# A pre-activated binary convolution and an involution: odd depthwise sums of the first tile in tap slots, parameter rows on three queues, squares and signs in pieces, joined mirror copies, the last sum on TensorE

### Which function is being tuned?

```python
def _gn(v, G=32, eps=1e-05):          # mean and variance over 2 channels x 56 x 56
    ...
def _L0_conv_ref(x, ...):
    residual = x
    h = jnp.sign(jnp.sign(x))
    h = depthwise_3x3(h, jnp.sign(dw_weight))       # 64 groups, padding 1
    h = _bn(_prelu(h, prelu1_a), ...)
    h = jnp.einsum('bchw,oc->bohw', jnp.sign(h), jnp.sign(pw_weight))
    h = _bn(_prelu(h, prelu2_a), ...)
    return h + residual
def _L1_conv_ref(x, W, b):                          # involution, K = 3
    filters = jnp.einsum('bchw,oc->bohw', x, W) + b[None, :, None, None]
    ...                                             # 9 filters for each channel and pixel
    return jnp.sum(patches * filters, axis=-1)

x = x + _L0_conv_ref(_gn(x), ...)
x = x + _L1_conv_ref(_gn(x), W, b)
```

### What was edited?

- Tile 0's depthwise jobs 1 and 3 sum into a slot of `tap_ps`, not into `dw_ps`.
- The ten parameter rows are loaded by three queues (SyncE 1, GpSimd 3, ScalarE 6), not two. Depthwise waits for its diagonals (`diag_ready`); the small matmul behind the constants moves to the first pointwise.
- Tile 1's squares are taken in four pieces between tile 0's jobs; its signs in two pieces, the first ahead of tile 0's second norm.
- The mirror copies of two quarters go out as one DMA.
- In the last tile no quarter takes the GpSimd way of the odd quarters. Planes 0 to 5 of the last quarter are added in `dw_ps` by float32 matmuls with the identity; VectorE adds plane 6 and then the paired plane 7.
- The mean's add on ScalarE stands two units later; some places in the courses move.

```diff
...
         def on_pool(g):
-            return g % 2 == 1
+            return g % 2 == 1 and g < (TILES - 1) * QUARTERS
+        def pooled(g):
+            return sum(on_pool(n) for n in range(g + 1))
+        def kept(g):
+            return g + 1 - pooled(g)
...
+        def in_ring(t, j):
+            return t.first and j % 2 == 1
+        def dw_banks(t, j):
+            return tap_ps[:, slots["dw", j][0], :, :] if in_ring(t, j) else dw_ps[:, :, :]
         def slots_in_turn():
...
             for g in units:
+                for t, j in jobs(g, AB_DELAY):
+                    if in_ring(t, j):
+                        freed["dw", j] = len(freed)
                 for t, j in jobs(g, X1_DELAY):
...
             for g in units:
-                uses = [("tap", g) for _ in taps(g)] + [("job", t.count(JOBS, j)) for t, j in jobs(g, PW_DELAY)]
+                uses = [("dw", j) for t, j in jobs(g, 0) if in_ring(t, j)] + [("tap", g) for _ in taps(g)] + [("job", t.count(JOBS, j)) for t, j in jobs(g, PW_DELAY)]
                 for use in uses:
...
-        def row(eng, n, v):
+        def row(eng, n, v, landed=rows_in):
             eng.dma_start(prm_rows[n:n + 1, :].rearrange("o (s c) -> o s c", s=2),
-                          v.rearrange("(o c) -> o c", o=1).unsqueeze(1).broadcast_to([1, 2, C])).then_inc(rows_in, 16)
+                          v.rearrange("(o c) -> o c", o=1).unsqueeze(1).broadcast_to([1, 2, C])).then_inc(landed, 16)
...
         def _(sp):
-            for n, v in ((1, gam1), (4, var1), (9, var2)):
-                row(sp, n, v)
+            row(sp, 4, var1)
             sp.dma_start(dw_raw, dw.rearrange("c a i j -> c (a i j)").unsqueeze(0).broadcast_to([2, C, KK])).then_inc(signed_in, 16)
...
                 if t.last and qq == QUARTERS - 1:
-                    sp.wait_ge(last_summed, 4)
+                    sp.wait_ge(last_summed, 2)
                 else:
...
                     own, other = slice(side * C, side * C + C), slice(P - C - side * C, P - side * C)
-                    for qq in range(half * 2, half * 2 + 2):
-                        first = (2 * qq + side) * ROWS + 1
-                        sp.dma_start(mirror[own, t.par, qq, :, :], q[other, t.par, first:first + ROWS, :]).then_inc(mirrored[half], 16)
+                    of_quarters = q[other, t.par, 1:1 + H, :].rearrange("p (q s r) w -> p q s r w", s=2, r=ROWS)
+                    sp.dma_start(mirror[own, t.par, 2 * half:2 * half + 2, :, :],
+                                 of_quarters[:, 2 * half:2 * half + 2, side, :, :]).then_inc(mirrored[half], 16)
...
             pool.memset(pw_block[:], 0.0).then_inc(half_ready, 1)
+            for n, v in ((0, a1), (7, bet2), (8, mu2)):
+                row(pool, n, v, rows_too)
             pool.wait_ge(pool_set, 3)
...
                 else:
-                    pool.wait_ge(paired, g // 2 + 1)
+                    pool.wait_ge(paired, kept(g))
                     pool.tensor_tensor(pr[6], pr[6], pr[7], ALU.add).then_inc(summed67, 1)
...
                 if on_pool(g):
-                    pool.wait_ge(summed67_first, g // 2 + 1)
-                    pool.wait_ge(mean_added, g // 2 + 1)
+                    pool.wait_ge(summed67_first, pooled(g))
+                    pool.wait_ge(mean_added, pooled(g))
                     pool.tensor_tensor(pr[6], pr[6], pr[8], ALU.add).then_inc(summed67, 1)
...
             pe.wait_ge(ident32_ready, 1)
-            pe.wait_ge(rows_in, 16 * 10)
+            pe.wait_ge(rows_in, 16 * 7)
+            pe.wait_ge(rows_too, 16 * 3)
             pe.matmul(tap_ps[:, 0, 0, 0:10], prm_rows[:], ident_f32[0:10, 0:10], start=True, stop=True).then_inc(prm_turned, 1)
...
             pe.matmul(tap_ps[:, 2, 0, P:2 * P], pw_block[:], ident_sg[:], start=True, stop=True).then_inc(pw_turned, 1)
-            pe.wait_ge(pwk_ready, 1)
-            pe.matmul(tap_ps[:, 2, 1, 0:1], pw_k[:], minus_k_terms[:], start=True, stop=True).then_inc(k_ready, 1)
...
                 was, n = before
-                if was == "job":
+                if was == "dw":
+                    pe.wait_ge(ab_done, n + 1)
+                elif was == "job":
                     pe.wait_ge(x1_done, n + 1)
                 elif n % KK == PAIR_K and not on_pool(n // KK):
-                    pe.wait_ge(paired, n // KK // 2 + 1)
+                    pe.wait_ge(paired, kept(n // KK))
                 else:
...
                     if u == half * UNITS // 2:
-                        pe.wait_ge(mirrored[half], t.count(64, 64))
+                        pe.wait_ge(mirrored[half], t.count(32, 32))
                 for out_side in range(2):
...
+            def add_to_last(k):
+                g = TILES * QUARTERS - 1
+                pe.wait_ge(ab_done, TILES * JOBS)
+                pe.wait_ge(prod_done, KK * g + k + 1)
+                for half in range(2):
+                    mm = pe.matmul(dw_ps[:, half, 0:CH], ident_f32[:], prod[:, g % BUFS, k, half * CH:half * CH + CH],
+                                   start=(k == 0), stop=(k == PAIR_K - 3))
+                if k == PAIR_K - 3:
+                    mm.then_inc(last_added, 1)
             def depthwise(t, j, taps):
-                if t.first and taps.start == 0:
-                    pe.wait_ge(signs_part, j + 1)
+                if t.n < 2 and taps.start == 0:
+                    pe.wait_ge(signs_part, j + 1 if t.first else 5 + j // 2)
+                    if t.n == 1 and j == 0:
+                        pe.wait_ge(w_copied, 1)
                 elif j == 0 and taps.start == 0:
-                    pe.wait_ge(signs_done, t.count(1, 1))
-                    if t.n == 1:
-                        pe.wait_ge(w_copied, 1)
+                    pe.wait_ge(signs_done, t.count(1, -1))
+                banks = dw_banks(t, j)
                 if taps.start == 0:
-                    wait(pe, ab_done, t.count(JOBS, j))
+                    if in_ring(t, j):
+                        wait_slot("dw", j)
+                    else:
+                        wait(pe, ab_done, j - 1 if t.first else t.count(JOBS, j))
                 for k in taps:
...
                             first = (2 * j + chunk) * ROWS + dy
-                            mm = pe.matmul(rows3(dw_ps[to, image, 0:CH]), dw_diag[own, k, own],
+                            mm = pe.matmul(rows3(banks[to, image, 0:CH]), dw_diag[own, k, own],
                                            signs[own, t.par, first:first + ROWS, dx:dx + WD],
...
                 if t.first and j == 0:
+                    pe.wait_ge(pwk_ready, 1)
+                    pe.matmul(tap_ps[:, 2, 1, 0:1], pw_k[:], minus_k_terms[:], start=True, stop=True).then_inc(k_ready, 1)
                     pe.wait_ge(consts_ready, 1)
...
+            pe.wait_ge(diag_ready, 1)
             for g in units:
...
                     unit(t, u)
+                    if t.last and u in ADD_TO_LAST:
+                        for k in ADD_TO_LAST[u]:
+                            add_to_last(k)
                 for part in range(3):
...
-            for n, v in ((0, a1), (2, bet1), (3, mu1), (5, a2), (6, gam2), (7, bet2), (8, mu2)):
+            for n, v in ((9, var2), (5, a2), (1, gam1), (3, mu1), (2, bet1), (6, gam2)):
                 row(nc.scalar, n, v)
...
                     act.wait_ge(signs_set, 1)
-                acts(ab[:, j % 2, 0, :, :], dw_ps[:, :, 0:CH], ACT.Sign, scale=c_(A_SC), bias=c_(A_BI))
-                acts(ab[:, j % 2, 1, :, :], dw_ps[:, :, 0:CH], ACT.Sign, scale=c_(B_SC), bias=c_(B_BI)).then_inc(ab_done, 1)
+                banks = dw_banks(t, j)
+                acts(ab[:, j % 2, 0, :, :], banks[:, :, 0:CH], ACT.Sign, scale=c_(A_SC), bias=c_(A_BI))
+                acts(ab[:, j % 2, 1, :, :], banks[:, :, 0:CH], ACT.Sign, scale=c_(B_SC), bias=c_(B_BI)).then_inc(ab_done, 1)
...
+            def signs_second(a, z):
+                acts(signs[:, 1, 1 + a:1 + z, 1:1 + WD], rows3(xb[:, 1, :])[:, a:z, :], ACT.Sign,
+                     bias=s_(Tile(1), NM0)).then_inc(signs_part, 1)
             def sign0(t):
...
                 act.wait_ge(nm0_done, t.count(1, 1))
+                if t.n == 1:
+                    signs_second(0, 30)
+                    return
                 wait(act, dw_ready, t.count(JOBS, -JOBS))
...
                                     bias=s_(t, NM0)).then_inc(signs_part, 1)
-                    acts(s_(t, SUM0_B), s_(t, SUM0_B), ACT.Copy).then_inc(signs_done, 1)
                     return
...
                         q_half(t, half)
+                if once("signs_rest", g):
+                    signs_second(30, H)
                 for t in tiles("inverse", g, 1):
...
+            def square_piece(t, n):
+                piece = centred[:, n * QP:(n + 1) * QP]
+                then(v.tensor_scalar(piece, xb[:, t.x_slot, n * QP:(n + 1) * QP], s_(t, NM0), None, ALU.add))
+                v.scalar_tensor_tensor(piece, piece, 1.0, piece, ALU.mult, ALU.mult,
```

(87 more changed lines are left out.)

### Where does the old version spend its time?

One profiled execution on the slowest core, in us unless ns is written; L12 is line 12 of the kernel. 1 busy time (PEld: TensorE's weight loads), 2 busy tenths in 40 slices (PEclk: granted clock), 3 DMA queues, 4 the chain that ended last, 5 costly groups with the idle time before them and its releaser, 6 DMA issues.

```text
span 770.3 us, 18752 instructions
## 1 busy us (share of the span) xinstructions
PE 614.4 (80%) x7977; PEld 252.9 (33%) x7977; DVE 686.5 (89%) x988; ACT 491.7 (64%) x614; POOL 629.7 (82%) x421
## 2 busy tenths in 40 slices
PE   0628869888898989888898979888898988898880
PEld 0313324333342433343333423333333433332210
DVE  4346969999998989999998989999999989999998
ACT  5544877676857686776858586777868576725000
POOL 1030595989898898989899899989899899999996
PEclk9857999999999999999999999999999999999996
DMA  5206588898988889898988889898989887897982
GB/s 191 79 1 168 90 178 197 169 237 179 236 189 202 199 192 251 174 237 174 225 202 209 196 189 249 185 239 173 244 178 228 190 190 152 186 189 149 203 173 85
DMA packets 39683, 142.10 MB, mean 184 GB/s; under 512 B 4784, under 2 KB 12976, under 8 KB 37680
## 3 DMA queue, kind: packets, MB, share of 16 engines
q0 software_dynamic: 17136, 75.87, 53.6%
q1 hardware_dynamic: 22436, 65.04, 26.1%
q10 hardware_dynamic: 28, 0.00, 0.0%
HBM read 26.03 MB, written 25.69 MB: 67 GB/s over the span
## 4 chain that ended last, share of the span: by engine, by line
POOL 55%; DMA 19%; issue 9%; DVE 8%; ACT 4%; PE 4%; ACTq 1%; SPq 0%; POOLq 0%
DMA prod<-prod 18%; POOL prod L352 11%; POOL prod L346 11%; POOL ob L361 9%; POOL prod L319 6%; POOL prod L339 5%; POOL prod L331 4%; DVE prod L807 4%; POOL prod L328 4%; POOL st L306 2%; PE dw_ps L447 2%; ACT ab L497 1%; POOL st L304 1%; PE tap_ps L427 1%; ACT unused L497 1%
## 5 line engine op out<-in xcount | busy, mean ns | idle before, releaser
L427 PE MATMUL tap_ps<-q,w_t 64*64 64x392 f32 x2304 | 484.5, 509 | 51.8 <-DMA mirror<-q 20.4
L807 DVE SCALAR_TENSOR_TENSOR prod<-tap_ps,bias,q 128x784 f32<-128x784 f32 x480 | 474.6, 1026 | 35.4 <-PE tap_ps L427 32.9
L427 PE MATMUL tap_ps<-mirror,w_t 64*64 64x392 f32 x2304 | 478.2, 509 | 0.0
L427 PEld LDWEIGHTS tap_ps<-q,w_t 64*64 64x64 f32 x2304 | 149.3, 133 | 271.7 <-DVE prod L807 184.5
L497 ACT ACTIVATE ab<-dw_ps,col 128x784 bf16<-128x784 f32 x128 | 121.0, 995 | 97.7 <-PE dw_ps L447 97.7
L346 POOL TENSOR_TENSOR prod<-prod 128x784 f32<-128x784 f32 x63 | 135.4, 2150 | 9.1 <-DMA prod<-prod 9.1
L361 POOL TENSOR_TENSOR ob<-prod 128x784 f32<-128x784 f32 x63 | 142.2, 2258 | 0.2 <-POOL prod L352 0.2
L447 PE MATMUL dw_ps<-signs,dw_diag 64*64 64x392 bf16 x2304 | 134.8, 337 | 8.5 <-ACT ab L497 8.5
L427 PEld LDWEIGHTS tap_ps<-mirror,w_t 64*64 64x64 f32 x2304 | 136.2, 133 | 0.4 <-issue 0.4
L319 POOL DMA_DIRECT2D prod<-prod x63 | 80.5, 1278 | 65.1 <-DVE prod L807 64.8
L352 POOL TENSOR_TENSOR prod<-prod 128x784 f32<-128x784 f32 x63 | 132.9, 2110 | 0.0
(11 more groups left out here) (111 smaller groups left out, 443.5 us busy)
## 6 DMA issues: line engine op xcount, KB each, us to landing
prod<-prod POOLq DMA_DIRECT2D x63, 1176.0 KB, 10.6
out_dram<-ob SPq DMA_DIRECT2D x64, 392.0 KB, 7.6
xb<-in_x_dram SPq DMA_DIRECT2D x15, 1568.0 KB, 9.5
mirror<-q SPq DMA_DIRECT2D x128, 101.5 KB, 2.4
xb<-in_x_dram SPq DMA_DIRECT2D x2, 784.0 KB, 5.7
prod<-in_L_conv_W_dram SPq DMA_DIRECT2D x1, 288.0 KB
prm_rows<-in_L_conv_prelu_a_dram ACTq DMA_DIRECT2D x2, 0.5 KB
prm_rows<-in_L_conv_bn_var_dram SPq DMA_DIRECT2D x2, 0.5 KB
```

What stands on the lines that cost most here:

```text
L427: mm = pe.matmul(rows3(tap_ps[to, slot, side, 0:CH]), w_t[own, k, :], moving, start=True, stop=True)
L807: v.scalar_tensor_tensor(place.rearrange("p j (a b) -> p j a b", b=WD), psum.rearrange("p j (a b) -> p j a b", b=WD), s_(t, B4) if k == 4 ...
```

### What were the times without the change?

| | |
|---|---|
| time, median of 3 runs | 772.26 us (769.34 to 773.81) |
| the profiled execution's own time | 772.17 us |
| its span in the trace | 770.3 us |
| busy: PE, DVE, ACT, POOL | 614.4, 686.5, 491.7, 629.7 us |
| DVE and POOL busy from 500 to 600 us | 94.74 and 91.13 us |
| mean TensorE clock granted, of full speed | 0.959 |
| first depthwise matmul of tile 0 | 18.91 us |
| last `x1_sum` of tile 0 begins | 42.67 us |
| first half of tile 0's `q` begins (ACT) | 54.89 us |
| first tap matmuls begin | 60.87 us |
| last product's end, first wide add's begin (DVE) | 753.89, 753.91 us |
| last VectorE add begins | 766.53 us |

### Faster or slower?

Run time went down by 3.5%.

The changed kernel takes 745.19 us (median of 4 runs, 743.95 to 746.65) where the kernel before takes 773.0 us (now the median of 4 runs): the ratio is 0.965, with a 95% interval of 0.9613 to 0.9687. The profiled execution took 743.95 us, its span is 742.1 us, 28.2 us less than before.

The account below looks back on a forecast made before the run. VectorE (about 95% busy) and GpSimd (91%) were taken to bound the kernel between first and last product. Run-up 12, tail 6 and middle 1 us gave 19 off 772: 753 us, between 743 and 763.

Parts of the forecast that it names:

- the middle: Between the first product and the last: earlier mirror copies may give 1 us; almost nothing taken from VectorE or GpSimd.
- Run-up: Before the first product in tile 0: shortened by 12 us in all.
- The two depthwise buffers and the depthwise sums that no longer wait for the constants: Tile 0's depthwise jobs: up to 2.2 us off each of three handovers, some 3 us at job 0; 8 us counted.
- The two small GpSimd steps of tile 0's second variance: Before the first product: with tile 1's long VectorE squares done before these steps, 3.5 us won.
- The fewer issues ahead of the first tap: Before the first product: one or two mirror issues fewer, worth about 1 us.
- Tail: Behind the last product: shorter adds replace 13.6 us of wide and small adds; 6 us won.
- the last taps: At the kernel's end: held back 1 to 2 us by the float32 identity matmuls.
- The matmuls with the identity: At the kernel's end: 12 float32 matmuls at 0.5 to 0.7 us each, holding the end back 3 to 4 us.
- The way to slower: Odd quarters: GpSimd waits 0.95 us for ScalarE's later mean add in each of 30; 29 us back, 782 us; slower 0.04.

### Why was the prediction right, and where it was too small?

The way and the size of the forecast (753 us, 19 us won) were right; 27.8 us were won, so the sum was 9 us short, and most of that lies in one term, the middle. **The main cause of the measured outcome** is a run-up that is 14.1 us shorter: the first tap matmuls begin at 46.75 us, not at 60.87. With a single depthwise buffer for tile 0 alone they begin at 56.40, and with tile 1's squares in one piece alone at 52.95. The second cause is the joined mirror copies: with the copies split again and nothing else changed, the kernel took 757.49 us and lost 12.7 us of span.

- *Run-up, 12 us forecast.* It gave 14.1. The two depthwise buffers and the depthwise sums that no longer wait for the constants were put at 8 us; the last `x1_sum` of tile 0 begins 9.4 us sooner (33.29 for 42.67). Of that, 3.2 us are the earlier start of the first job's signs (18.88 for 22.05), and 5.9 the shorter way from there to the last job's signs (8.4 us for 14.3). With one buffer alone the kernel took 757.26 us. The two small GpSimd steps of tile 0's second variance took 1.83 and 3.64 us before, and the same two some 0.9 us together earlier in that run; the forecast took 3.5 us for that, though its own figures give 4.6, and 4.6 came. With the squares in one piece alone the steps took 1.83 and 3.63 us again. The fewer issues ahead of the first tap were put at 1 us; from the start of `q` to the first tap there are 5.83 us for 5.98, since one copy of two quarters lands later than one of a single quarter (3.25 us in the chain, not 2.25). The three terms add up to 12.5 us, not 12.
- *Tail, 6 us forecast.* It gave 6.4, less 1.0 for one more pair, so 5.4. Behind the last tap's product the path is 9.1 us shorter; the last taps are 2.7 us slower, where 1 to 2 were expected, since TensorE puts 1.51 us of adds behind each of three taps. The matmuls with the identity took 0.35 to 0.38 us each and not 0.5 to 0.7, so the last of them ended 1.4 us after the last pair (735.88 to 737.29) and held the end back by that, not by 3 to 4 us. No run changed the tail alone.
- *Middle, 1 us forecast: the step that failed.* The forecast said that the change takes almost nothing from VectorE and GpSimd between the first product and the last, and that the middle may give 1 us through earlier mirror copies. The middle gave 9.4: 3.8 at the border of tile 0 and tile 1, 5.6 behind it. With the joined copies alone the kernel before won 7.3 us there and took 763.32 us. The forecast looked at when a copy arrives, but of TensorE's waits between 100 and 700 us only 2.3 us, one wait, were ended by a copy. What mattered was the queue: eight issues held SyncE for some 6 to 7 us in each later tile, four for about 4. At the first border the last copies moved beside a fold, the DMA that adds three planes to three others, and not ahead of it; in the later tiles x's load was issued behind that DMA, and not ahead of it. The late fold held up GpSimd, its small steps for the next tile, ScalarE's signs, and TensorE's in-order program. Before, GpSimd waited 9.1 us for folds between 100 and 700 us, in ten tiles; now it waits 0.8. The page before put 18% of its chain on folds, which the forecast passed over; now it is 6%.
- *The way to slower* named ahead, the mean's add two units later, did not come: with that and the other steady places put back alone the kernel took 746.11 us, no different from 745.19.

That a load that is issued earlier makes the fold land earlier is read from the traces: in the eleven last tiles with a load, 15.1 us on average with the load 0.6 us behind the fold, 14.2 with the load 2.0 us ahead. It was not tried by moving the load alone. Why the joined copies are worth 12.7 us of span in the changed kernel and 8.5 in the kernel before stays open. When the run-up ends has a part in it: with one depthwise buffer and the copies joined, 3.7 us were lost behind the first tap as well, and GpSimd waited 3.7 us for folds, which took 14.6 us with the load as far ahead.

### What carries over to other kernels?

Count the issues on a DMA queue, and look at what stands behind them: a copy that comes in time can still push a large load beside another transfer that somebody does wait for. Where the chain of waits puts a large share on one DMA, ask what else is in flight when it is slow, tile by tile, before giving the middle of the kernel a gain of nothing. In a run-up, look at each engine's small steps as well as at the large ones: here two buffers for a handover, and no long VectorE operation beside a GpSimd step on the path, were worth most of what the run-up gave.

### What did the runs show of the hardware that was not expected?

- A GpSimd step on one element a partition took 3.63 us beside a VectorE operation of 3.42 us that reads SBUF for both inputs, and 0.56 us without it. The Trainium skill says so in "SBUF — State Buffer", section "Who interferes with whom": a VectorE instruction with two SBUF inputs contends with a GpSimd instruction that reads SBUF, the port pair that they share is an exclusive lock, and the order of issue decides who blocks. The trace agrees: VectorE had started 0.2 us earlier (42.40 and 42.61), and GpSimd ended 0.4 us after it. Another such step took 1.83 us beside a VectorE operation of 1.84 us that reads one tile and a scalar column, and 0.30 us without it.
- The same thing the other way round may be in the tail of before: the first wide add, 2,352 elements a partition, took 7.43 us beside GpSimd's adds, the second 4.13 us; an add of 784 elements behind them, beside nothing, took 0.97 us, so three times as many would take about 2.9 (estimate). No run isolates it.
- With the copies split, copies of the same size landed after 2.1 us when the queues were free, 5.5 us when the last part moved beside a fold of 1.2 MB, and 12.7 us right behind x's load. The Trainium skill says in "DMA: Bandwidth & Descriptors", section "Queues, rings and completion order", that on each DMA engine descriptors are taken in ring order. The copy behind x's load on the same queue agrees with it: from 99.5 to 106.5 us that queue moved 1.54 MB of the load and none of the copies.
- Float32 matmuls with a full 128 x 128 identity and 392 columns came every 0.35 to 0.38 us (12 in 4.16, 4 in 1.51 us).
- In the kernel before, the granted clock fell to 1.2 GHz for a few us at a time after TensorE had waited at a tile's border (four times between 100 and 700 us, after waits of 1.7 to 2.3 us), and taps behind such a wait took 0.86 us, not 0.49. In the changed kernel the clock stayed at 2.4 GHz from 100 to 700 us.
